# Reading the residual input earlier and tile by tile, and storing the last mask sums later

## The chip, the cores and the metric

The kernel runs on one core of one Trainium2 chip. The metric is the device time of one execution in microseconds (us). TensorE, VectorE, ScalarE and POOL (GpSimd) compute; the queues SP, ACT (ScalarE's) and POOL issue the transfers between the chip's HBM and the on-chip tiles, and 16 DMA engines carry them.

## The reference

The input x has 2 images of 512 channels of 64 x 64 pixels. Two layers follow each other, and each adds its result to its own input. The first layer matters here. It takes x through a group norm; a 3 x 3 depthwise convolution, a layer norm over channels and a GELU then give, by two matrices, an offset (2 x 9 x 16 values a pixel) and a softmax mask (9 x 16). A projection of the normalised x is sampled bilinearly at the 9 displaced points of each of 16 channel groups, weighted by the mask and summed; a last 512 x 512 matrix and a bias give the value that is added to x:

```python
x = x + _L0_conv_ref(_gn(x), ...)   # deformable convolution
x = x + _L1_conv_ref(_gn(x), ...)   # four parallel convolutions, sorted by score
```

The x that is added is the input itself, not the normalised one.

## The kernel before

The channels lie in 4 tiles of 128 partitions. H holds one image with a border of one pixel (4 tiles of 66 x 66 per partition). It first holds x, is normalised in place, and so x has to be read a second time for the residual sum.

For each image the first layer has two stages, with a barrier of all engines behind each.

The cells stage runs over 8 chunks of 8 image rows. In a chunk TensorE does the depthwise convolution of two channel tiles and VectorE that of the other two, TensorE the projection and the offset matrix, ScalarE the copies and functions. VectorE then sums the products of tent functions and mask into `cell_acc`, 7 x 7 cell weights for each pixel and group, nine products per chunk. Between these sums it works on the layer norm of the next chunk: `variances` (line 1557 on) asks POOL for a power (`inverse_root`, line 655), and `centre` (line 1564) waits for it. SP stores `cell_acc` to the DRAM tensor `cell_d` with 28 DMAs (`store_cells`, line 432). When they have landed POOL clears `cell_acc` for the next chunk (line 675), and VectorE's next sums wait for that. The last chunk's sums can only be stored once the stage is over.

The sample stage runs over 8 units: half h of the image's rows (32), quarter q of its columns (16). A unit has 8 steps k. Each step multiplies projected pixels (`p_ring`) by cell weights (`w_ring`, 4 slots, so step k + 4 reuses the slot of step k); TensorE sums all into four banks (lines 1191 and 1194). The cell weights of a step are loaded by `load_weights` (line 400), block 0 by SP and block 1 by ACT, the sources by SP (`load_sources`, line 409). The first four slots and unit 0's sources are loaded ahead of the barrier. ScalarE copies the four banks out when a unit is done (line 906), and its loads for the next unit stand behind these copies on its own queue. TensorE applies the last matrix to unit u inside unit u + 1 (line 1165), and VectorE adds the result to x in H (`residual`, line 1653). It waits once for each half of x, `res_x[h]`, before units 0 and 4. POOL stores the sum to `mid_d` (`store_x1`, line 443): the upper half behind unit 3, most of the lower half behind unit 6.

Behind the barrier of the cells stage each queue begins so: SP loads the upper half of x into H (line 567, four DMAs of 1 MB) and stores half of the last mask sums (14 DMAs), then loads weights for steps 4 to 7 of unit 0; ACT stores the other half (14 DMAs), then loads weights; POOL loads the lower half of x (line 682, four DMAs of 1 MB). Half h = 1 waits for the last mask sums (`cell_last`).

Of the kernel before, what the change touches and what calls it, by code (L numbers as in the profile page):

```python
# [32 lines left out]
CT = C // P  # L33
ROWS = 8
PX = ROWS * SIDE
CHUNKS = SIDE // ROWS
# [5 lines left out]
TILES = PX // P  # L42
# [21 lines left out]
UNITS_S = QUARTERS * HALVES  # L64
# [9 lines left out]
DW_PE = 2  # L74
# [100 lines left out]
def conv_preact_program(nc, x, chan, in_w, in_b, wom, bom, out_w, w31, wmain_o, w33_o, w1_o, wa_o,  # L175
                        bn, fuse, score, score_col, consts, out):
    with ExitStack() as ctx:
# [3 lines left out]
        def sem(name):  # L181
            return ctx.enter_context(nc.semaphore(name))
# [93 lines left out]
        l0w_in, hc_ready = sem("l0w_in"), sem("hc_ready")  # L276
        dw_done, y2_done, stat_ps, musq_done, ln_done, gelu_done = (sem(s) for s in ("dw_done", "y2_done", "stat_ps", "musq_done", "ln_done", "gelu_done"))
# [3 lines left out]
        dwd_ready, dw_ps, dw_sb = sem("dwd_ready"), sem("dw_ps"), sem("dw_sb")  # L281
        cell_out, cell_last, zero_d_out = sem("cell_out"), sem("cell_last"), sem("zero_d_out")
# [4 lines left out]
        step_done, bank_done = sem("step_done"), sem("bank_done")  # L287
        s_ready = sem("s_ready")
        outw_in, flag_ps, flag_ready, far_ready = sem("outw_in"), sem("flag_ps"), sem("flag_ready"), sem("far_ready")
        res_x = [sem(f"res_x{k}") for k in range(HALVES)]  # L290
# [29 lines left out]
        def after_far(per_step, count):  # L320
# [10 lines left out]


        (w_ring, p_ring, _, out_w_sb, s_buf) = views(
            [W_SLOTS, 2, KWIN, BLOCK * GROUPS], [KSTEPS, C], [13824], [CT, C], [CT, PX])
        assert W_SLOTS * W_TILE + KSTEPS * C == 15360
# [33 lines left out]
        def led(count):  # L369

            return count + 1

        def held(eng, semaphore, value):

            eng.wait_ge(semaphore, value)
            eng.sem_inc(passed, 1)

        def barrier(eng, k):

            eng.drain().then_inc(phase_done, 1)  # L380
            eng.wait_ge(phase_done, 5 * k)

        def image_rows(d, h):

            return [d.rearrange("(t p) f -> t p f", p=P)[t].rearrange("p (y x) -> p y x", y=SIDE)[:, h * HALF:(h + 1) * HALF]
                    for t in range(CT)]

        def map_rows(h):
            return [H4[:, t, 1 + h * HALF:1 + (h + 1) * HALF, 1:SIDE + 1] for t in range(CT)]

        def load_weights(eng, h, q, k, block):

            slot = k % W_SLOTS
            for r in range(source_rows(k)):
                lo, hi = rows_of(k, r)
                src = bass.AP(tensor=cell_d.tensor,
                              offset=h * (HALF * W_R) + q * (2 * BLOCK * W_X) + ((KROWS * k + r) * W_R + block * (BLOCK * W_X) + lo * W_I + (WIN - 1) * W_J),
                              ap=[[W_X - W_J, REACHED], [W_I, hi - lo], [1, BLOCK * GROUPS]])
                at = r * KCOLS + block * BLOCK
                eng.dma_start(w_ring[at:at + REACHED, slot, block, r + lo:r + hi, :], src).then_inc(w_in[slot], 16)  # L400

        def load_sources(eng, h, q, part):

            for r in range(KROWS):
                steps = [k for k in range(4 * part, 4 * part + 4) if r < source_rows(k)]
                src = bass.AP(tensor=proj_d.tensor,
                              offset=h * (HALF * PCOLS * C) + q * (QUARTER * C) + (KROWS * 4 * part + r) * (PCOLS * C),
                              ap=[[C, KCOLS], [KROWS * PCOLS * C, len(steps)], [1, C]])
                eng.dma_start(p_ring[r * KCOLS:(r + 1) * KCOLS, steps[0]:steps[0] + len(steps), :], src).then_inc(p_in[part], 16)
# [7 lines left out]
        def slot_free(eng, done, k, wait):  # L417

            if k >= W_SLOTS:
                wait(eng, step_done, done * (KSTEPS - 1) + (k - W_SLOTS + 1))  # L420
            elif k == W_SLOTS - 1:
                wait(eng, bank_done, done * CT)
            else:
                wait(eng, step_done, done * (KSTEPS - 1) + (k + W_SLOTS + 1 - (KSTEPS - 1)))

        def store_cells(eng, c, tiles, out_of):
            for k in tiles:
                for dy in range(WIN):
                    at = (2 * k + dy) * W_R + (WIN - 1 - dy) * W_I + (WIN - 1) * W_J
                    dst = bass.AP(tensor=cell_d.tensor, offset=c * (ROWS * W_R) + at,  # L430
                                  ap=[[W_X, P], [W_X - W_J, WIN], [1, GROUPS]])
                    eng.dma_start(dst, cell_acc[:, :, dy, k * GROUPS:(k + 1) * GROUPS]).then_inc(out_of, 16)  # L432
# [17 lines left out]
        def ph(n, k):  # L450
            return 2 + 5 * n + k
# [5 lines left out]
        def _(sp):  # L457
# [49 lines left out]
            for n in range(IMAGES):  # L507
# [55 lines left out]
                barrier(sp, ph(n, PH_CELLS))  # L563


                for dst, src in zip(map_rows(0), image_rows(x[n], 0)):
                    sp.dma_start(dst, src).then_inc(res_x[0], 16)  # L567
                store_cells(sp, CHUNKS - 1, range(TILES // 2), cell_last)

                def unit_loads(h, q, first, done):  # L570
                    for k in range(first, KSTEPS):
                        if k == 0:
                            sp.wait_ge(step_done, done * (KSTEPS - 1) + (4 - (KSTEPS - 1)))
                            load_sources(sp, h, q, 0)
                        if k == 4 and first == 0:
                            sp.wait_ge(bank_done, done * CT)
                            load_sources(sp, h, q, 1)
                        slot_free(sp, done, k, waits)
                        load_weights(sp, h, q, k, 0)

                unit_loads(0, 0, W_SLOTS, n * UNITS_S)
                with sp.Fori(1, QUARTERS) as q:
                    unit_loads(0, q, 0, q + n * UNITS_S)
                sp.wait_ge(cell_out, led(CELLS_OUT * (n + 1) * (CHUNKS - 1)))
# [9 lines left out]
                with sp.If(flag > 0):  # L594
                    with sp.Fori(0, CHUNKS) as c:
# [3 lines left out]
                        with sp.Fori(0, TILES) as k:  # L599
                            with sp.Fori(0, GROUPS) as g:  # L600
# [3 lines left out]
                                for r in range(2):  # L604
                                    src = bass.AP(tensor=proj_d.tensor, offset=g * GC + ((BEFORE + r) * PCOLS + BEFORE) * C,
                                                  ap=[[C, SIDE], [2 * PCOLS * C, SIDE // 2], [1, GC]])
                                    sp.dma_start(f_x[r * SIDE:(r + 1) * SIDE], src).then_inc(far_w[n], 16)
                                sp.wait_ge(far_sb[n], led(it + 1))
                                dst = bass.AP(tensor=samp_d.tensor, offset=g * (GC * PIXELS) + c * PX + k * P,
                                              ap=[[PIXELS, GC], [1, P]])  # L610
# [33 lines left out]
        def _(pool):  # L644
# [7 lines left out]
            def inverse_root(v, width, k):  # L652

                pool.wait_ge(pow_asked, k)
                pool.tensor_tensor(v, v, K[:, K_POWER:K_POWER + 1].to_broadcast([P, width]), ALU.pow).then_inc(pow_done, 1)
# [5 lines left out]
            for n in range(IMAGES):  # L661
# [7 lines left out]

                inverse_root(var[:, :], TILES, POW_IMAGE * n + 3)  # L670
                pool.memset(cell_acc, 0.0).then_inc(cell_zero, 1)
                with pool.Fori(1, CHUNKS) as c:
                    inverse_root(var[:, :], TILES, c + (POW_IMAGE * n + 3))
                    held(pool, cell_out, c * CELLS_OUT + led(n * (CHUNKS - 1) * CELLS_OUT))
                    pool.memset(cell_acc, 0.0).then_inc(cell_zero, 1)  # L675

                pool.wait_ge(xp_ps, led(TILES * CHUNKS * (n + 1)))
                pool.wait_ge(om_ready, led(CHUNKS * (n + 1)))
                pool.memset(w_ring, 0.0).then_inc(w_zero, 1)
                barrier(pool, ph(n, PH_CELLS))  # L680
                for dst, src in zip(map_rows(1), image_rows(x[n], 1)):
                    pool.dma_start(dst, src).then_inc(res_x[1], 16)
                store_x1(pool, n, 0, 0, 4, range(CT), n * UNITS_S + 4, x1_out)
                store_x1(pool, n, 1, 0, 3, range(CT), n * UNITS_S + 7, x1_out)
# [76 lines left out]
        def _(act):  # L761
# [26 lines left out]
            for g in range(GROUPS_W):  # L788
# [3 lines left out]
                u, ky = g // 3, g % 3  # L792
                src = ps[:, g % 4, 0:CT * P if u < UNITS_A or u >= UNITS else MT * P]
# [22 lines left out]
            for n in range(IMAGES):  # L816
# [77 lines left out]
                barrier(act, ph(n, PH_CELLS))  # L894


                store_cells(act, CHUNKS - 1, range(TILES // 2, TILES), cell_last)

                def unit(h, q, first, done):
                    for k in range(first, KSTEPS):  # L900
                        slot_free(act, done, k, held)
                        load_weights(act, h, q, k, 1)
                    held(act, o_ps, done * CT + CT)
                    for ct in range(CT):
                        act.wait_ge(bank_done, done * CT + (ct + 1))
                        act.activation(s_buf[:, ct, :].rearrange("p (r b q) -> p b r q", b=2, q=BLOCK),  # L906
                                       ps[:, ct, :].rearrange("p (b r q) -> p b r q", b=2, q=BLOCK), ACT.Copy).then_inc(s_ready, 1)

                unit(0, 0, W_SLOTS, n * UNITS_S)
                with act.Fori(1, QUARTERS) as q:  # L910
                    unit(0, q, 0, q + n * UNITS_S)
                act.wait_ge(cell_out, led(CELLS_OUT * (n + 1) * (CHUNKS - 1)))
# [1098 lines left out]
```

## Time and profile before

| | |
|---|---|
| median of 3 runs | 2828.34 us (2825.21 to 2828.7) |
| profiled execution | 2829.22 us, span 2827.4 us, mean granted TensorE clock 0.872 |
| TensorE busy | 2148.5 us, 76% of the span |
| VectorE busy | 1620.1 us, 57% |
| ScalarE busy | 569.9 us, 20% |
| POOL busy | 360.1 us, 13% |
| cells stage of image 0 ends | 728.5 us after the span's start |
| cells stage of image 1 ends | 2071.6 us |

The shares are means over stages that differ: VectorE is nearly always busy in the cells stages and seldom in the sample stages. A chain of waits goes back from the last instruction to what released each one. A row of a stretch (a window) gives its two moments and its length, then the busy time and number of instructions of TensorE (PE), its weight loads (PEld), VectorE (DVE), ScalarE (ACT) and POOL, then TensorE's granted clock as a share of full speed, the DMA share and GB/s; the DMA share is that of the 16 engines and can exceed 1 where packets overlap. In a timeline a bracket tells how long the engine was idle before a line and what released it; "issue" stands for a wait that the profile doesn't name. SPq, ACTq and PEq are the queues (sequencers) of the engines.

### The profile page before, as it was taken

Reading aid. Unit: us, or ns where it says so; the run is one execution under the profiler, and the core shown is the slowest. Engines: PE = TensorE matmul, PEld = TensorE weight load, DVE = VectorE, ACT = ScalarE, POOL = GpSimd, SP = SyncE. Lnnn points to the kernel's source line nnn. Section 1 sums busy time; section 2 is a strip of 40 time slices with the busy share of each in tenths; the row PEclk is TensorE's granted clock in tenths of the full one; section 3 lists DMA queues with packets and bytes.
Section 4 is the critical chain, followed back from the end, with each engine's and each line's share of the span. In section 5 each row is a group of like instructions: output and inputs, shape, how many; then the busy total and the mean of one; then the engine's idle time right before and its main releaser. Section 6 shows DMA issues by size and latency. Waiting matters only on the chain.

```text
span 2827.4 us, 31479 instructions
## 1 busy us (share of the span) xinstructions
PE 2148.5 (76%) x9514; PEld 1162.4 (41%) x9514; DVE 1620.1 (57%) x1950; ACT 569.9 (20%) x641; POOL 360.1 (13%) x311
## 2 busy tenths in 40 slices
PE   1779999994169686897975999999416868689797
PEld 1743433331024233386462343333103424338646
DVE  7537999998301012757283799999830101275725
ACT  0214334432000000200112433443200000020011
POOL 0020000012000001304013000001200000131402
PEclk9879999997578798899997999999757978899999
DMA  9241555545986866303151123333497686630301
GB/s 282 109 148 44 126 108 104 103 112 119 171 132 116 170 117 114 133 19 122 41 140 47 33 50 56 59 57 66 73 171 135 117 167 112 109 141 21 120 24 49
DMA packets 624222, 292.51 MB, mean 103 GB/s; under 512 B 466979, under 2 KB 572451, under 8 KB 620425
## 3 DMA queue, kind: packets, MB, share of 16 engines
q1 hardware_dynamic: 507065, 205.93, 33.9%
q0 software_dynamic: 16400, 57.16, 7.5%
q10 hardware_dynamic: 100672, 28.38, 6.8%
q8 instruction: 43, 0.70, 0.1%
q14 instruction: 42, 0.34, 0.0%
HBM read 190.83 MB, written 129.41 MB: 113 GB/s over the span
## 4 chain that ended last, share of the span: by engine, by line
PE 42%; DVE 21%; issue 11%; SPq 11%; DMA 8%; POOL 3%; ACTq 2%; ACT 1%; POOLq 0%; DVEq 0%
PE ps L1289 10%; SPq L432 9%; DVE R L1611 9%; PE ps L1165 8%; PE ps L1265 8%; PE ps L1194 7%; DMA R<-cell_d 4%; DVE R L1606 3%; PE ps L1110 2%; SPq L567 2%; ACTq L400 2%; DMA cell_d<-R 2%; POOL R L675 1%; DMA mid_d<-H 1%; DVE R L1565 1%
## 5 line engine op out<-in xcount | busy, mean ns | idle before, releaser
L1653 DVE SCALAR_TENSOR_TENSOR H<-ps,chan_sb,H 128x512 f32 x64 | 48.1, 752 | 674.8 <-PE ps L1165 674.8
L1289 PE MATMUL ps<-R 128*128 128x256 f32 x1728 | 380.1, 382 | 22.4 <-DVEq L1800 22.4
L1194 PE MATMUL ps<-R 110*32 110x176 f32 (+4 forms) x4096 | 276.3, 433 | 125.7 <-DMA R<-cell_d 125.7
L1289 PEld LDWEIGHTS ps<-R 128*128 128x128 f32 x1728 | 331.0, 192 | 72.6 <-DVEq L1800 23.6
L1110 PE MATMUL ps<-H,R 128*128 (+1 forms) x576 | 253.5, 599 | 33.8 <-POOL R L667 33.8
L1606 DVE TENSOR_TENSOR R<-R 128x1600 f32<-128x1600 f32 x144 | 261.1, 1822 | 27.0 <-POOL R L675 23.1
L1265 PE MATMUL ps<-H,R 128*128 x512 | 230.4, 612 | 53.7 <-issue 28.7
L1611 DVE TENSOR_TENSOR R<-R 128x1600 f32<-128x1600 f32 x144 | 261.8, 1818 | 0.5
L1149 PE MATMUL ps<-R 128*128 128x432 f32 x512 | 219.3, 593 | 55.6 <-ACT R L850 55.6
L1194 PEld LDWEIGHTS ps<-R 110*32 110x32 f32 (+1 forms) x4096 | 147.4, 135 | 267.0 <-DMA R<-cell_d 131.3
L1124 PE MATMUL ps<-R 128*128 128x512 f32 x512 | 245.9, 625 | 0.0
L1165 PE MATMUL ps<-R 128*128 128x512 f32 x512 | 231.9, 612 | 3.3 <-ACT R L906 3.3
L1191 PE MATMUL ps<-K,H 1*128 1x512 bf16 x64 | 38.5, 602 | 217.6 <-DVEq L380 110.7
L906 ACT ACTIVATE R<-ps 128x512 f32<-128x512 f32 x64 | 33.0, 603 | 790.7 <-PE ps L1194 790.7
L1110 PEld LDWEIGHTS ps<-H,R 128*128 128x128 f32 x576 | 110.3, 192 | 171.4 <-issue 171.4
L1149 PEld LDWEIGHTS ps<-R 128*128 128x128 f32 x512 | 108.7, 216 | 168.3 <-issue 99.4
L1265 PEld LDWEIGHTS ps<-H,R 128*128 128x128 f32 x512 | 99.2, 195 | 182.6 <-issue 182.6
L1548 DVE SCALAR_TENSOR_TENSOR R<-H,chan_sb,R 128x512 f32<-128x512 f32 x256 | 172.0, 747 | 0.0
L1124 PEld LDWEIGHTS ps<-R 128*128 128x128 f32 x512 | 102.6, 203 | 140.7 <-issue 140.5
L1165 PEld LDWEIGHTS ps<-R 128*128 128x128 f32 x512 | 99.7, 198 | 129.9 <-issue 126.2
L707 POOL DMA_INDIRECT out<-R,jobidx x64 | 77.6, 1213 | 439.6 <-DVEq L1868 361.9
L1789 DVE SCALAR_TENSOR_TENSOR R<-R 128x1056 f32<-128x1056 f32 (+2 forms) x96 | 71.7, 794 | 104.5 <-PE ps L1289 60.7
(192 smaller groups left out, 2140.4 us busy)
## 6 DMA issues: line engine op xcount, KB each, us to landing
cell_d<-zero_d SPq DMA_DIRECT2D x18, 1568.0 KB, 12.0
cell_d<-R SPq DMA_DIRECT2D x420, 56.0 KB, 3.1
R<-proj_d SPq DMA_DIRECT2D x128, 176.0 KB
R<-cell_d SPq DMA_DIRECT2D x416, 49.0 KB
R<-cell_d ACTq DMA_DIRECT2D x416, 49.0 KB
proj_d<-R SPq DMA_DIRECT2D x134, 128.0 KB, 2.2
H<-in_x SPq DMA_DIRECT2D x8, 2048.0 KB, 21.9
om_d<-R SPq DMA_DIRECT2D x16, 864.0 KB, 3.6
```

The source lines that it names most:

```text
L432: eng.dma_start(dst, cell_acc[:, :, dy, k * GROUPS:(k + 1) * GROUPS]).then_inc(out_of, 16)
L707: pool.indirect_dma_start(out=out, out_offset=bass.IndirectOffsetOnAxis(ap=jobidx[:, slot, n:n + 1], axis=0), in_=rbuf[:, slot, :], in_off ...
L1110: ins = pe.matmul(ps[:, DW_BANKS[t], :], dwd[:, t, tap, :], H4[:, t, bass.ds(c * ROWS + tap // 3, ROWS), tap % 3:tap % 3 + SIDE], start=(t ...
L1124: pe.matmul(bank, hc[:, t, k * P:(k + 1) * P], in_w_sb[:, t, :], start=(t == 0), stop=False)
L1149: ins = pe.matmul(om_bank(k), y[:, t, k * P:(k + 1) * P], wom_sb[:, t, :], start=(t == 0), stop=(t == CT - 1))
L1165: ins = pe.matmul(ps[:, 4 + o, :], out_w_sb[:, t, o * P:(o + 1) * P], s_buf[:, t, :], start=(t == 0), stop=(t == CT - 1))
L1194: ins = pe.matmul(ps[j * GC:(j + 1) * GC, ct, :].rearrange("p (b f) -> p b f", b=2)[:, :, lo * BLOCK:hi * BLOCK], p_ring[0:rows, k, g * GC ...
L1265: ins = pe.matmul(ps[:, 2 * s + m, :], w, src[:, t, bass.ds(row + ky, ROWS), kx:kx + SIDE], start=(q == 0), stop=(q == len(ts) - 1))
L1289: ins = pe.matmul(ps[:, a % 4, half * QPX:(half + 1) * QPX], u[:, at:at + P], v[:, t, :, kx:kx + SIDE], start=(k == 0), stop=(k == 3 * til ...
L1548: ins = dve.scalar_tensor_tensor(out=dst, in0=src, scalar=w, in1=dst, op0=ALU.mult, op1=ALU.add)
L1606: chain.did(dve.tensor_tensor(prod[:, q % 2], tx, u, ALU.mult))
L1611: return dve.tensor_tensor(acc, acc, prod[:, q % 2], ALU.add)
```

## The change

The upper half of x is loaded in the cells stage, by POOL instead of SP: behind the memset for chunk 5, with waits for the depthwise work and the copies of six chunks. The lower half's first tile is loaded at the start of the sample stage as before, and its next three tiles each wait for the end of one more unit (`bank_done`). The two stores of the last mask sums move behind unit 0's part of their queues; on ACT that is behind its copies out of unit 0's banks.

```diff
--- before.py
+++ after.py
@@ -563,10 +563,6 @@
                 barrier(sp, ph(n, PH_CELLS))
 
 
-                for dst, src in zip(map_rows(0), image_rows(x[n], 0)):
-                    sp.dma_start(dst, src).then_inc(res_x[0], 16)
-                store_cells(sp, CHUNKS - 1, range(TILES // 2), cell_last)
-
                 def unit_loads(h, q, first, done):
                     for k in range(first, KSTEPS):
                         if k == 0:
@@ -579,6 +575,7 @@
                         load_weights(sp, h, q, k, 0)
 
                 unit_loads(0, 0, W_SLOTS, n * UNITS_S)
+                store_cells(sp, CHUNKS - 1, range(TILES // 2), cell_last)
                 with sp.Fori(1, QUARTERS) as q:
                     unit_loads(0, q, 0, q + n * UNITS_S)
                 sp.wait_ge(cell_out, led(CELLS_OUT * (n + 1) * (CHUNKS - 1)))
@@ -669,16 +666,30 @@
 
                 inverse_root(var[:, :], TILES, POW_IMAGE * n + 3)
                 pool.memset(cell_acc, 0.0).then_inc(cell_zero, 1)
-                with pool.Fori(1, CHUNKS) as c:
+                LOWER = CHUNKS // 2 + 2
+
+                def clear(c):
                     inverse_root(var[:, :], TILES, c + (POW_IMAGE * n + 3))
                     held(pool, cell_out, c * CELLS_OUT + led(n * (CHUNKS - 1) * CELLS_OUT))
                     pool.memset(cell_acc, 0.0).then_inc(cell_zero, 1)
 
+                with pool.Fori(1, LOWER) as c:
+                    clear(c)
+                upper = n * CHUNKS + LOWER
+                pool.wait_ge(dw_ps, DW_PE * upper)
+                pool.wait_ge(dw_done, upper)
+                pool.wait_ge(hc_ready, upper)
+                for dst, src in zip(map_rows(0), image_rows(x[n], 0)):
+                    pool.dma_start(dst, src).then_inc(res_x[0], 16)
+                with pool.Fori(LOWER, CHUNKS) as c:
+                    clear(c)
                 pool.wait_ge(xp_ps, led(TILES * CHUNKS * (n + 1)))
                 pool.wait_ge(om_ready, led(CHUNKS * (n + 1)))
                 pool.memset(w_ring, 0.0).then_inc(w_zero, 1)
                 barrier(pool, ph(n, PH_CELLS))
-                for dst, src in zip(map_rows(1), image_rows(x[n], 1)):
+                for u, (dst, src) in enumerate(zip(map_rows(1), image_rows(x[n], 1))):
+                    if u:
+                        pool.wait_ge(bank_done, (n * UNITS_S + u) * CT)
                     pool.dma_start(dst, src).then_inc(res_x[1], 16)
                 store_x1(pool, n, 0, 0, 4, range(CT), n * UNITS_S + 4, x1_out)
                 store_x1(pool, n, 1, 0, 3, range(CT), n * UNITS_S + 7, x1_out)
@@ -894,8 +905,6 @@
                 barrier(act, ph(n, PH_CELLS))
 
 
-                store_cells(act, CHUNKS - 1, range(TILES // 2, TILES), cell_last)
-
                 def unit(h, q, first, done):
                     for k in range(first, KSTEPS):
                         slot_free(act, done, k, held)
@@ -907,6 +916,7 @@
                                        ps[:, ct, :].rearrange("p (b r q) -> p b r q", b=2, q=BLOCK), ACT.Copy).then_inc(s_ready, 1)
 
                 unit(0, 0, W_SLOTS, n * UNITS_S)
+                store_cells(act, CHUNKS - 1, range(TILES // 2, TILES), cell_last)
                 with act.Fori(1, QUARTERS) as q:
                     unit(0, q, 0, q + n * UNITS_S)
                 act.wait_ge(cell_out, led(CELLS_OUT * (n + 1) * (CHUNKS - 1)))
```

## Rows read from the trace of the kernel before

**Rows 1.** Page, chain that ended last: shares of the span by line

```profile
PE ps L1289 10%; SPq L432 9%; DVE R L1611 9%; PE ps L1165 8%; PE ps L1265 8%; PE ps L1194 7%; DMA R<-cell_d 4%; DVE R L1606 3%; PE ps L1110 2%; SPq L567 2%; ACTq L400 2%; DMA cell_d<-R 2%; POOL R L675 1%; DMA mid_d<-H 1%; DVE R L1565 1%
```

**Rows 2.** Stretches, image 0, units 0, 1, 4, 5: interval, length, busy by engine

```profile
728.59:803.97 75.38, 19.01 (x260) 9.80 (x261) 0.00 (x0) 2.06 (x4) 6.89 (x4) 0.59 1.08 177
803.97:845.21 41.24, 33.72 (x293) 15.68 (x293) 5.79 (x8) 2.06 (x4) 0.00 (x0) 0.87 0.74 124
...
926.11:979.23 53.12, 33.37 (x293) 15.19 (x293) 5.79 (x8) 2.07 (x4) 6.74 (x4) 0.79 0.82 172
979.23:1019.72 40.49, 33.15 (x292) 15.79 (x293) 5.79 (x8) 2.07 (x4) 0.00 (x0) 0.88 0.70 123
```

**Rows 3.** Chain of waits, unit 0 of image 0: start us, us, what

```profile
746.18 11.30 SPq L567
...
785.31 2.85 DMA R<-cell_d
```

**Rows 4.** Timelines of the engines, image 0: start, us, engine, line, operation, count

```profile
728.56 28.92 SPq L567 DMA_DIRECT2D H<-in_x  x4
728.56 46.50 ACTq L432 DMA_DIRECT2D cell_d<-R  x14
728.83 5.19 POOL L682 DMA_DIRECT2D H<-in_x  x3 [23.60 <-DVEq L380]
...
732.00 7.85 PE L1194 MATMUL ps<-R 110*32 110x80 f32 x104
...
757.52 25.86 SPq L432 DMA_DIRECT2D cell_d<-R  x14
760.41 1.70 POOL L682 DMA_DIRECT2D H<-in_x  x1 [26.40 <-issue]
...
788.21 7.75 PE L1194 MATMUL ps<-R 110*32 110x176 f32 x128 [48.35 <-DMA R<-cell_d]
...
796.40 0.34 ACTq L400 DMA_DIRECT2D R<-cell_d  x1
...
803.97 0.60 PE L1191 MATMUL ps<-K,H 1*128 1x512 bf16 x1 [8.01 <-DMA R<-cell_d]
```

**Rows 5.** Timeline of TensorE, image 1: first matmuls of units 0 and 1

```profile
2071.71 0.60 PE L1191 MATMUL ps<-K,H 1*128 1x512 bf16 x1 [55.99 <-DVEq L380]
...
2147.74 0.60 PE L1191 MATMUL ps<-K,H 1*128 1x512 bf16 x1 [8.10 <-DMA R<-cell_d]
```

**Rows 6.** Timelines in the cells stage: POOL's first power, then chunk 5

```profile
205.86 1.04 POOL L655 TENSOR_TENSOR var<-var,K 128x4 f32<-128x4 f32 x1 [31.98 <-DVE var L1560]
...
566.39 2.72 POOL L675 MEMSET R<- 128x3136 f32 x1 [46.98 <-DMA cell_d<-R]
580.43 2.51 POOL L655 TENSOR_TENSOR var<-var,K 128x4 f32<-128x4 f32 x1 [11.32 <-DVE var L1560]
583.73 0.68 DVE L1564 TENSOR_TENSOR R<-var,K 128x512 f32<-128x512 f32 x1
...
608.76 18.01 SPq L432 DMA_DIRECT2D cell_d<-R  x28
```

**Rows 7.** Stretches: loading x for image 1, cells stage; page's DMA issues

```profile
1416.00:1422.00 6.00, 6.00 (x29) 5.27 (x28) 3.47 (x6) 0.69 (x1) 0.00 (x0) 1.00 1.01 218
570.00:590.00 20.00, 17.18 (x33) 6.72 (x32) 19.76 (x15) 3.08 (x4) 2.51 (x1) 0.83 0.11 26
...
proj_d<-R SPq DMA_DIRECT2D x134, 128.0 KB, 2.2
```

**Rows 8.** POOL's loads of x (line 682): landing times, timeline of image 1

```profile
DMA to landing us min/median/max: 10.4/18.7/28.8
...
2071.96 5.24 POOL L682 DMA_DIRECT2D H<-in_x  x3 [23.61 <-DVEq L380]
2104.60 1.69 POOL L682 DMA_DIRECT2D H<-in_x  x1 [27.40 <-issue]
```

**Rows 9.** Line 700, indirect loads: duration ns min/median/max, first and last start

```profile
L700 POOL DMA_INDIRECT R<-mid_d,jobidx x64: 1017/1058/2003, 1141.0 to 2806.4; - x64
```

## The prediction, made before the changed kernel was run

> **What bounds the kernel now.** I read the page's chain first, its list by line. Among matmuls and sums stand two entries that do no arithmetic: the SP queue's issues of line 432 (9% of the span) and of line 567 (2%, some 57 us) [rows 1]. Line 567 is the load that the change moves. Next come the stretches of the sample stage, cut at each unit's first matmul. Unit 1 takes 41.24 us; unit 0 takes 75.38 us, in which TensorE is busy for 19.01 us [rows 2]. Then the chain inside unit 0: it runs through SP's issues of the upper residual (the last tile alone 11.30 us) and fourteen stores of cells to a load of cell weights, issued at 785.31 and landed 2.85 us later, where the matmuls go on [rows 3]. The timeline shows the price: TensorE waits 48.35 us ahead of step 4 for R<-cell_d, and meanwhile SP issues four residual tiles (28.92 us) and 14 stores (25.86 us), ACT 14 stores (46.50 us), POOL the four lower tiles [rows 4]. The second image repeats it, with 76.03 us from the first matmul of unit 0 (2071.71) to that of unit 1 (2147.74) [rows 5]. So this stretch is bound by queues filled ahead of unit 0's remaining loads, and by transfers: the DMA share of unit 0 is 1.08, that of unit 1 is 0.74 [rows 2].
>
> **The change, part by part, for one image.** Time 0 is the release of the barrier, 728.56.
>
> *Unit 0 loses the queue ahead of its loads.* SP has then only the 18 loads of steps 4 to 7 to issue, ACT likewise, each as soon as its slot is free. Steps 0 to 3 take 11.3 us (to 739.85) [rows 4]. In unit 1, where nothing stands ahead of these loads, TensorE is busy for 33.72 of 41.24 us, and what is left is no more than one boundary wait such as the 8.01 us ahead of it; so steps 4 to 7 do not wait [rows 2, 4]. I put 1.0 us for POOL's first lower tile running beside the loads. Steps 4 to 7 take 7.75 us at the lower clock (granted 0.59 in this unit) [rows 2, 4]. ScalarE's queue goes on 0.4 us after their end (795.96 to 796.40) [rows 4].
>
> *The stores of the last mask sums now stand behind unit 0.* SP's 14 are issued once step 3 has freed the last slot, with 8 us of matmuls and the eviction still ahead, so they lie mostly beside work; if they last as long as ACT's, they share ACT's price below. ACT's 14 come after its evictions and ahead of all its loads for unit 1: they are on the path. The nearest row is the cells stage, 28 such stores on SP in 18.01 us, 0.64 us each [rows 6]: 14 x 0.64 = 9.0 us. The other end is 46.50 us for the same fourteen beside 8 MB of residual [rows 4]. I take 9.0, since here, as in the cells stage, the stores are the main traffic; 46.5 is kept for a rival. The loads of unit 1 then need what they need now, 7.6 us from the first issue to the first matmul (796.40 to 803.97) [rows 4]. Nobody waits early for the stores: their reader is unit 4.
>
> *The lower half goes one tile at a time.* Tile 1 starts at the barrier, tiles 2, 3 and 4 when units 0, 1 and 2 have finished, which is just when ScalarE issues the loads that the next unit waits for. The rows show what POOL's transfers do to a unit: in unit 4 it stores 4 MB of x1, and the unit takes 53.12 us where the next takes 40.49 [rows 2]. That is 12.6 us for 4 MB, 3.1 us a tile. The bounds are 0 (more traffic can't shorten a wait for a load) and a full tile time, 1.05 MB at 218 GB/s, which the load of x into H reaches at a DMA share of 1.01 [rows 7]: 4.8 us. I take 3.1: tile 2 delays unit 1, tiles 3 and 4 add 6.3 us to units 2 and 3. Their reader is again unit 4.
>
> So unit 1 begins at 11.3 + 1.0 + 7.75 + 0.4 + 9.0 + 7.6 + 3.1 = 40.2 us, where the mean of the two images is 75.7: **35.5 us saved**, of which 6.3 go to tiles 3 and 4.
>
> *The upper half in the cells stage.* POOL first waits for six chunks' depthwise work and flat copies; when it comes there the sums of chunk 5 are under way, so this is long done and the waits cost nothing. The four DMAs follow the memset of 566.39 directly, at 569.11. Behind them on POOL stands the power for chunk 6's variance (580.43 now); for it waits VectorE's line 1564 (583.73), and behind that are the remaining sums, SP's 28 stores and the next memset, a cycle that I take to have no spare time [rows 6]. Three issues cost 5.19 us [rows 4] and are done by 574.3. The fourth starts only when the third has landed: in the second image POOL's issues began at 2071.96, the third so at 2075.4; its landing is the longest of the line, 28.8 us, which ends at 2104.2; the fourth began at 2104.60, after 27.40 us of "issue" [rows 8]. In the cells stage the DMA engines are nearly idle (share 0.11 from 570 to 590) [rows 7], so I take 218 GB/s: 569.11 + 1.7 for the first descriptors + 3 x 4.8 + 1.6 until the landing is known (a 128 KB store lands after 2.2 us [rows 7], 0.6 of it transfer at that rate) = 586.9. With 0.3 to react and 1.7 for the fourth issue POOL is free at 588.9. By then VectorE stands still, and the power takes 1.04 us, not the 2.51 that it takes beside a running VectorE [rows 6]. Line 1564 then starts at about 590.2, **6.5 us late**. The bounds are 0 (the third lands in time) and 19.9: a fourth issue 31.6 us after the first, as in unit 0 (728.83 to 760.41 [rows 4]).
> The Trainium skill ("DMA: Bandwidth & Descriptors", section "Anatomy of one DMA — SWDGE (gpsimd) path") prices a DMA from this queue at about 2.0 us plus its bytes at 436 GB/s; an estimate from that page has three tiles landed in some 9 us and POOL free in time, which gives rival 1's sum. The trace does not agree for the load into H: 218 GB/s at a share of 1.01 [rows 7].
>
> *The sum.* 35.5 - 6.3 - 6.5 = 22.7 us an image, 45.4 for both. The profiled execution took 2829.22 us (span 2827.4), 0.03% above the median of 2828.34; 2829.2 - 45.4 gives **2784 us**.
>
> **The rivals.**
> 1. *No hold in the cells stage.* If the third tile lands by about 579, the power is in time: 2 x (35.5 - 6.3) = 58.4, so 2771 us. For it: idle DMA engines, and POOL's faster power when VectorE pauses. Against it: no row in which this load exceeds 218 GB/s.
> 2. *A long hold.* POOL's power takes 2.4 times as long beside a running VectorE [rows 6]. If the issues are shut out in the same way until VectorE itself stops at line 1564 (583.7), then 17.8 us of transfers, 0.3, 1.7 and 1.1 follow: 604.6, a stall of 21, near the upper bound of 19.9. 2 x (35.5 - 6.3 - 21) = 16.4, so 2813 us. Against it: POOL's 64 indirect issues of the second layer, where VectorE works too, take 1.06 us in the median and 2.00 at most [rows 9], a hold of one instruction and not of a stretch.
> The Trainium skill ("SBUF — State Buffer", section "Who interferes with whom") has a VectorE instruction with two SBUF inputs contend with a GpSimd instruction that reads SBUF, not with one that only writes it. For the power, which reads, the trace agrees (1.04 against 2.51 us [rows 6]); by the rule's second half rival 2 would not occur, and no row shows that half.
> 3. *The transfers bind, not the queues.* Unit 0 has a DMA share of 1.08 [rows 2]. If it is bytes that fill its 75 us, taking 6 of 8 tiles away saves 6 x 4.8 = 29.0, and tiles 3 and 4 return at full price, 9.7: 29.0 - 9.7 - 6.5 = 12.8, so 2804 us. For it: shares above 1. Against it: SP had not issued the loads that TensorE waits for before its stores ended at 783.38 [rows 4].
> 4. *Slower: the stores give it all back.* If ACT's 14 stores take 46.5 us again, now between units 0 and 1, with SP's 14 and tile 2 in the same DMA engines, unit 1 begins 37.5 us later: 35.5 - 37.5 - 6.3 - 6.5 = -14.8, so 2859 us. It decides above 9.0 + 22.7 = 31.7 us, 2.3 us a store. For it: that row, and SP's 14 at 25.86. Against it: both were measured against 8 MB, of which one tile is left, and the cells stage pays 0.64 us a store.
> 5. *The change does not shorten the wait.* Then TensorE would wait ahead of step 4 for something that the change leaves in place. The sources and the first four slots are loaded ahead of the barrier and the residual is first read in unit 1, so I see nothing: 2829 us, a part of the chance for no change.
>
> **How the numbers follow.** The forecast, with its own range of 2764 to 2802, has 0.54; rival 1 0.14, rival 2 0.12, rival 3 0.09, rival 4 0.07, rival 5 and other sums near zero 0.04. About 0.2%, 5.7 us, is what a measurement of this kernel tells from no change. The first four are faster by more than that, together 0.89, of which 0.02 go to slower for a long hold and bound transfers at once: 0.87 faster, 0.04 same, 0.09 slower. The range for 8 in 10 runs from 2758 (39 us saved in unit 0, 3 lost after) to 2815, which holds rivals 1 to 3 at their centres and leaves out rivals 4 and 5 and half of rival 2's spread.
>
> **What would show it.** Right: the wait ahead of step 4 falls from 48.35 us to a few; ACT's 14 stores stand between units 0 and 1 and last about 9 us; unit 1 starts some 40 us after unit 0; units 2 and 3 grow by about 3; in the cells stage the load of the upper half starts right behind chunk 5's memset, its fourth issue follows some 12 us of "issue", and line 1564 then waits 6 to 7 us for POOL, once an image. Wrong: a wait ahead of step 4 that stays above 20, stores of over 31 us between the units, or line 1564 without a wait (rival 1) or with one near 20 (rival 2).

## The result, and the profile after

The changed kernel takes 2815.69 us in the median against 2828.68 us before; the ratio is 0.9952 with a 95% interval of 0.994 to 0.9964. By the ratio that is faster by 13.6 us (10 to 17), where 45 were forecast, and the median lies 0.7 us above the range of 2758 to 2815. The first image of the profiled execution shows where it went. The page's chain has lost SP's residual load, and ACT's stores have come in its place (compare [rows 1]):

```profile
PE ps L1299 10%; DVE R L1621 8%; PE ps L1175 8%; PE ps L1275 8%; PE ps L1204 7%; SPq L432 7%; DMA R<-cell_d 5%; DVE R L1616 3%; PE ps L1120 2%; ACTq L400 2%; DMA cell_d<-R 2%; DMA mid_d<-H 2%; ACTq L432 1%; POOL R L674 1%; DVE R L1575 1%
```

The stretches of units 0, 1 and 2 (interval, length, busy time by engine, TensorE's clock, DMA share, GB/s; before: [rows 2]):

```profile
734.81:788.96 54.15, 19.59 (x260) 8.95 (x261) 0.00 (x0) 2.06 (x4) 3.41 (x2) 0.69 0.98 155
788.96:832.95 43.99, 32.96 (x292) 16.37 (x293) 5.79 (x8) 2.06 (x4) 1.68 (x1) 0.85 0.55 106
832.95:876.64 43.69, 32.97 (x292) 14.91 (x293) 5.79 (x8) 2.06 (x4) 1.69 (x1) 0.85 0.75 139
```

Unit 0 fell from 75.38 to 54.15 us and not to 40.2; units 1 and 2 grew by about 3 us each, as forecast. (In the second image unit 0 fell from 76.03 to 52.02 us, and units 1 and 2 grew by 4.8 and 3.8.) TensorE's timeline around the two places where it waits for cell weights, then the queues' (before: [rows 4]; lines 1204, 1201 and 400 are the same code as 1194, 1191 and 400 before):

```profile
747.60 2.70 PE L1204 MATMUL ps<-R 110*32 110x176 f32 x32 [1.45 <-DMA R<-cell_d]
...
788.96 0.60 PE L1201 MATMUL ps<-K,H 1*128 1x512 bf16 x1 [32.29 <-DMA R<-cell_d]
832.95 0.60 PE L1201 MATMUL ps<-K,H 1*128 1x512 bf16 x1 [11.03 <-DMA R<-cell_d]
...
738.85 8.59 SPq L400 DMA_DIRECT2D R<-cell_d  x18
747.49 14.44 SPq L432 DMA_DIRECT2D cell_d<-R  x14
762.27 5.68 SPq L409 DMA_DIRECT2D R<-proj_d  x5
768.22 10.45 SPq L400 DMA_DIRECT2D R<-cell_d  x20
...
756.73 0.51 ACTq L432 DMA_DIRECT2D cell_d<-R  x1
757.27 0.59 ACTq L432 DMA_DIRECT2D cell_d<-R  x1
757.89 21.78 ACTq L432 DMA_DIRECT2D cell_d<-R  x12
780.09 36.36 ACTq L400 DMA_DIRECT2D R<-cell_d  x38
```

The wait of 48.35 us ahead of step 4 is gone (1.45). But ahead of unit 1 TensorE now waits 32.29 us where it waited 8.01, since ACT issues its 14 stores from 756.73 to 779.67: 22.9 us where the sum had 9.0. In the cells stage, POOL's and VectorE's timelines (before: [rows 6]):

```profile
565.80 2.71 POOL L674 MEMSET R<- 128x3136 f32 x1 [46.98 <-DMA cell_d<-R]
568.46 5.19 POOL L683 DMA_DIRECT2D H<-in_x  x3
587.17 1.70 POOL L683 DMA_DIRECT2D H<-in_x  x1 [13.52 <-issue]
588.87 1.05 POOL L652 TENSOR_TENSOR var<-var,K 128x4 f32<-128x4 f32 x1
...
589.96 0.69 DVE L1574 TENSOR_TENSOR R<-var,K 128x512 f32<-128x512 f32 x1 [6.74 <-POOL var L652]
```

The fourth tile waits 13.52 us, the power comes behind it, and VectorE stands for 6.74 us. So the first image gains 75.38 - 54.15 = 21.2 us at unit 0, loses 2.8 and 3.2 at units 1 and 2 and 6.7 in the cells stage: 8.5 us. Twice that is 17, the upper end of what the timings show. The span of this execution fell by only 7.2 us, because in the second image the last store of x1 took long (chain of waits, first and second image, after and then before):

```profile
1107.40 16.32 DMA mid_d<-H
...
2442.81 26.13 DMA mid_d<-H
```

```profile
1115.59 16.27 DMA mid_d<-H
...
2460.43 15.57 DMA mid_d<-H
```

Up to these stores the changed kernel is ahead by 8.2 us in the first image and by 17.6 in the second; the second store itself loses 10.6. In the profiles of the ten kernels below it took 16.2 to 16.4 us in the first image and anything from 15.6 to 26.2 in the second, whatever they changed. Why is open; it is not laid to the change.

### The profile page after: what moved, and what is told of

Its sections match the earlier page's. It is cut to its first block, busy times and chain, and to the rows that moved or that the text cites. A ratio compares the mean times of both kernels' runs of the same rounds, so it can differ in the third digit from the quotient of the medians.

```text
span 2820.2 us, 31485 instructions
## 1 busy us (share of the span) xinstructions
PE 2149.0 (76%) x9514; PEld 1160.2 (41%) x9514; DVE 1620.6 (57%) x1950; ACT 569.9 (20%) x641; POOL 369.6 (13%) x319
## 4 chain that ended last, share of the span: by engine, by line
PE 42%; DVE 21%; issue 12%; DMA 9%; SPq 7%; ACTq 4%; POOL 3%; ACT 1%; POOLq 0%; DVEq 0%
PE ps L1299 10%; DVE R L1621 8%; PE ps L1175 8%; PE ps L1275 8%; PE ps L1204 7%; SPq L432 7%; DMA R<-cell_d 5%; DVE R L1616 3%; PE ps L1120 2%; ACTq L400 2%; DMA cell_d<-R 2%; DMA mid_d<-H 2%; ACTq L432 1%; POOL R L674 1%; DVE R L1575 1%
```

## The experiments

Two theories of the missing 28 to 32 us were tested. *Shared engines*: a store costs about 0.6 us of the DMA engines when nothing runs beside it, and at the boundary of units 0 and 1 SP's stores, SP's sources and loads for unit 1, and tile 2 run beside ACT's. *Own cost*: ACT's queue needs 1.6 us a store anywhere. "The first theory" and "the second theory" below are these two. The runs went on several chips; each ratio is to the kernel before on the same chip.

**1. The fourth upper tile moved behind chunk 6's memset.**

```diff
-                for dst, src in zip(map_rows(0), image_rows(x[n], 0)):
+                top = list(zip(map_rows(0), image_rows(x[n], 0)))
+                for dst, src in top[:3]:
                     pool.dma_start(dst, src).then_inc(res_x[0], 16)
-                with pool.Fori(LOWER, CHUNKS) as c:
-                    clear(c)
+                clear(LOWER)
+                for dst, src in top[3:]:
+                    pool.dma_start(dst, src).then_inc(res_x[0], 16)
+                clear(LOWER + 1)
```

> Only the upper half's fourth tile moves, behind the memset for chunk 6, so that POOL never has to wait for room before the power of chunk 6. Theory 'hold': in the changed kernel line 1574 of VectorE waited 6.74 us for POOL, once an image, and all of it reached the end of the stage (the first cells stage ended 6.3 us later than before). Then the wait goes, the stage ends near 728.5 us again, and the time is 2 x 6.7 = 13 us below the changed kernel: about 2802 us (0.991 of the kernel before). Rival 'absorbed': the wait is given back later in the stage or in the sample stage, and the time stays near 2816 (0.995).

Measured: 2805.65 us, ratio 0.9912 (0.9882 to 0.9942), 10 us below the changed kernel where 13 were expected; the two intervals just touch. VectorE's wait is gone, and the sample stage of the first image starts at 727.46 instead of 734.81. Of these 7.35 us 0.6 were there before the hold (chunk 5's memset starts at 565.21 instead of 565.80), so the hold was real, and all of its 6.7 us reached the barrier of this image.

**2. Both queues' last stores moved into unit 1, behind the loads of step 5** (in `unit_loads` and `unit`; unit 1 taken out of the loop):

```diff
                         load_weights(act, h, q, k, 1)
+                        if stores and k == 5:
+                            store_cells(act, CHUNKS - 1, range(TILES // 2, TILES), cell_last)
...
-                store_cells(act, CHUNKS - 1, range(TILES // 2, TILES), cell_last)
-                with act.Fori(1, QUARTERS) as q:
+                unit(0, 1, 0, 1 + n * UNITS_S, True)
+                with act.Fori(2, QUARTERS) as q:
```

> SP's and ACT's last stores of cells move from the boundary of units 0 and 1 into unit 1, behind the loads of step 5, where TensorE has 15 us of the last matrix ahead of it. Theory 'order': the 32.3 us wait ahead of unit 1 is made of the 23 us in which ACT issues 14 stores ahead of its loads; it falls to 11, like the two boundaries behind it that also carry a tile, and unit 1 grows by 0 to 6 us because the stores outlast their cover. The time falls by 2 x (15 to 21): 2774 to 2786 us (0.981 to 0.985). Rival 'bytes': the DMA engines are full there (share 1.09), so what unit 1 gains at its start it loses at step 6 and at the next boundary, 15 us or more, and the time stays within 10 us of the changed kernel, 2806 to 2816 (0.992 to 0.995).

Measured: 2793.68 us, ratio 0.9867 (0.9822 to 0.9911), between the two. TensorE's waits in units 1 and 2, and ACT's stores:

```profile
765.19 0.60 PE L1205 MATMUL ps<-K,H 1*128 1x512 bf16 x1 [9.66 <-DMA R<-cell_d]
772.33 2.54 PE L1208 MATMUL ps<-R 110*32 110x160 f32 x32 [3.22 <-DMA R<-cell_d]
804.93 2.78 PE L1208 MATMUL ps<-R 110*32 110x128 f32 x64 [5.00 <-DMA R<-cell_d]
818.27 0.60 PE L1205 MATMUL ps<-K,H 1*128 1x512 bf16 x1 [10.55 <-DMA R<-cell_d]
...
777.16 19.70 ACTq L432 DMA_DIRECT2D cell_d<-R  x14
```

The wait ahead of unit 1 fell from 32.29 to 9.66 us: the order on ACT's queue made it. But 28 stores on two queues took 19.7 us, longer than the 15 us of the last matrix that were to cover them, and unit 1 grew from 44.0 to 53.1 us (765.19 to 818.27).

**3. The residual as changed, the stores left where they were** (ahead of unit 0's loads on both queues; ACT's part of the edit).

```diff
+                store_cells(act, CHUNKS - 1, range(TILES // 2, TILES), cell_last)
+
                 def unit(h, q, first, done):
...
                 unit(0, 0, W_SLOTS, n * UNITS_S)
-                store_cells(act, CHUNKS - 1, range(TILES // 2, TILES), cell_last)
```

> The residual as in the changed kernel, the last stores where the kernel before has them: ahead of unit 0's remaining loads on both queues. This is the residual's part of the change alone. Theory 'shared engines': a store costs what the traffic beside it makes it cost; with only tile 1 and the other queue's stores beside them, ACT's 14 take 14 to 20 us instead of 46.5, of which steps 0 to 3 cover 11; TensorE waits 10 to 14 us ahead of step 4, the boundary wait returns to 11, and unit 1 starts 40 to 45 us after unit 0 instead of 54: 2796 us (0.988), so that moving the stores was a loss beside leaving them. Rival 'own cost': a store issued by ACT costs 1.7 us or more wherever it stands; ACT's 14 take 24 us or more, the wait ahead of step 4 is 18 or more, and the time is within 6 us of the changed kernel (0.993 to 0.997).

Measured: 2806.67 us, ratio 0.991 (0.9882 to 0.9939). ACT's stores took 20.0 us, the upper end of what the first theory said. The wait ahead of step 4 was 16.44, and unit 1 starts 46.4 us after unit 0 instead of 54.2, both longer than the first theory said and shorter than the second; the time is 9 us below the changed kernel and 11 above the first theory's. The residual's part alone is worth more than the whole change.

**4. Only SP's 14 stores moved into unit 1.** The edit is that of run 2, on SP alone.

> Only SP's 14 stores move into unit 1; ACT's stay between units 0 and 1. Theory 'shared engines': ACT's stores took 23.3 us because until 762 they shared the DMA engines with SP's stores and after that with SP's sources and weights and tile 2; without SP's stores, SP's loads move ahead of them and ACT's 14 take 13 to 17 us; the wait ahead of unit 1 falls from 32 to 22 to 26, and the time is 12 to 20 us below the changed kernel: 2796 to 2804 us (0.988 to 0.991). Rival 'own cost': they take 22 us or more again, 2813 to 2818 us (0.994 to 0.996).

Measured: 2805.16 us, ratio 0.9918 (0.9882 to 0.9954); ACT's stores took 21.7 us (756.70 to 778.38), nearly what the second theory said, while the wait ahead of unit 1 fell to 26.17 us and the time lies close to what the first theory said. But SP's sources and loads had moved to 747.95 and after, so other traffic had taken the place of the stores removed, and the run tells less than it was meant to.

**5. All 28 stores on ACT, at the start of the stage.**

```diff
-                store_cells(sp, CHUNKS - 1, range(TILES // 2), cell_last)
...
+                store_cells(act, CHUNKS - 1, range(TILES), cell_last)
...
-                store_cells(act, CHUNKS - 1, range(TILES // 2, TILES), cell_last)
```

> As the run with the stores first, but all 28 last stores are issued by ACT and none by SP. Theory 'shared engines': a store of 896 pieces of 64 B costs about 0.70 us of the DMA engines that both queues share (28 on two queues took 20.0 us), so 28 on one queue take 18 to 21 us and the wait ahead of step 4 stays at 15 to 18 us. Rival 'own cost': ACT's queue needs 1.4 us a store; 28 take 38 to 42 us and the wait grows to 34 or more.

Measured (one execution): 2819.45 us; 28 stores in 29.72 us, 1.06 each, and a wait of 22.79 us ahead of step 4. Neither expectation holds; that one queue also has a pace of its own is not excluded, since the same 28 took 20.0 us on two queues (run 3), where SP's loads did not run beside them. But a store on ACT cost 1.06 us here and 1.64 in the changed kernel, which a fixed cost of the queue can't do.

**6. Only the stores moved, the residual as before** (SP's part of the edit to the kernel before; ACT's is the same on its queue).

```diff
-                store_cells(sp, CHUNKS - 1, range(TILES // 2), cell_last)
...
                 unit_loads(0, 0, W_SLOTS, n * UNITS_S)
+                store_cells(sp, CHUNKS - 1, range(TILES // 2), cell_last)
```

> The kernel before with only the stores moved behind unit 0; both halves of the residual as before, so that with this run each part of the change stands alone. Theory 'shared engines': the 8 MB and the 28 stores need the same time of the DMA engines in whatever order; the wait ahead of step 4 falls from 48 to 25 to 32 us (SP's four tiles are still ahead of its loads), the wait ahead of unit 1 grows from 8 to 20 to 30, and unit 1 starts 70 to 78 us after unit 0: 2823 to 2834 us (0.998 to 1.002). Rival 'order': the stores go beside work there, and unit 1 starts 60 us after unit 0: 2798 us (0.989).

Measured: 2839.56 us, ratio 1.0039 (1.0015 to 1.0063): slower. The waits are 35.80 us ahead of step 4 and 23.89 ahead of unit 1, and unit 1 starts 78.95 us after unit 0 (before: 75.38). With runs 3 and 6 each part stands alone: the residual's part 0.991, the stores' part 1.0039, both together 0.9952.

**7. Tiles 2 to 4 of the lower half one unit later.**

```diff
-                        pool.wait_ge(bank_done, (n * UNITS_S + u) * CT)
+                        pool.wait_ge(bank_done, (n * UNITS_S + u + 1) * CT)
```

> The changed kernel with tiles 2, 3 and 4 of the lower half each one unit later, so that none of them shares the boundary of units 0 and 1 with the stores. Theory 'shared engines': the boundary loses a full tile time, 4.8 us: the wait ahead of unit 1 is 26 to 28.5 us instead of 32.3, ACT's 14 stores take 18 to 20 us instead of 23, the wait ahead of unit 2 stays near 11, that ahead of unit 4 grows from 6.7 to 11. Rival 'own cost': ACT's stores take 22 to 24 us again and the wait ahead of unit 1 is 30 or more.

Measured (one execution): 2816.37 us; ACT's stores took 19.2 us (755.10 to 774.30), 3.7 less, as the first theory said, but the wait ahead of unit 1 only fell to 30.05, as the second said. The waits ahead of units 2, 3 and 4 are 12.05, 11.44 and 10.93: a tile costs the boundary that it meets.

**8 and 9. ACT's stores by themselves, and beside SP's loads alone.** Both have run 4's and run 7's edits; run 8 (label e9) also holds SP's loads for unit 1 back:

```diff
                 unit_loads(0, 0, W_SLOTS, n * UNITS_S)
+                sp.wait_ge(cell_last, CELLS_OUT * n + 16 * (TILES // 2) * WIN)
```

> A measurement of ACT's 14 stores by themselves, at the boundary of units 0 and 1: SP's stores go into unit 1, tile 2 a unit later, and SP's loads for unit 1 wait until ACT's 14 have landed. Theory 'shared engines': with nothing beside them they take what SP's take in the cells stage, 0.64 us each, 9 us in all (up to 11); the value that the prediction used is then right for stores alone and wrong beside other traffic. Rival 'own cost': ACT's 14 take 15 us or more even so.

> The same, but SP's sources and loads for unit 1 are not held back, so that they alone run beside ACT's 14 stores. Theory 'shared engines': the loads add 5 to 10 us to the 9 to 11 of the run before, 15 to 19 us in all, where SP's stores and tile 2 are not there at all. Rival 'own cost': the same length in both runs, within 2 us.

Measured (one execution each): 2807.18 and 2802.26 us. ACT's timeline by itself, then beside SP's loads:

```profile
754.86 0.43 ACTq L432 DMA_DIRECT2D cell_d<-R  x1
755.32 0.58 ACTq L432 DMA_DIRECT2D cell_d<-R  x1
755.93 7.51 ACTq L432 DMA_DIRECT2D cell_d<-R  x12
```

```profile
757.93 0.47 ACTq L432 DMA_DIRECT2D cell_d<-R  x1
758.43 0.65 ACTq L432 DMA_DIRECT2D cell_d<-R  x1
759.11 15.15 ACTq L432 DMA_DIRECT2D cell_d<-R  x12
```

By themselves the 14 stores take 8.6 us (754.86 to 763.44), 0.61 each. Beside SP's sources and weights they take 16.3 us (757.93 to 774.26), with tile 2 as well 21.7 (run 4), with SP's stores but without tile 2 19.2 (run 7), with both 22.9 (the changed kernel). The second image repeats the order: 8.6, 15.6, 22.2, 21.0 and 22.5 us. The last step is not resolved: in run 1, whose boundary is that of the changed kernel, the stores take 24.6 and 21.4 us. The stretches of these stores: alone, beside the loads, and in the changed kernel, from first issue to last:

```profile
754.86:763.44 8.58, 0.00 (x0) 0.00 (x0) 0.00 (x0) 1.53 (x4) 0.00 (x0) 0.72 0.68 81
```

```profile
757.93:774.26 16.33, 0.00 (x0) 0.00 (x0) 0.00 (x0) 1.51 (x4) 0.00 (x0) 0.58 0.88 142
```

```profile
756.73:779.67 22.94, 0.00 (x0) 0.00 (x0) 0.00 (x0) 1.52 (x4) 1.68 (x1) 0.58 1.09 168
```

The DMA share goes from 0.68 to 0.88 to 1.09. So the length of the stores is set by the traffic beside them, on other queues, and not by a fixed cost of ACT's queue. That the 16 DMA engines are what the queues share is read from these shares and not shown apart from anything else on the way; and the share alone does not give the length, as the stores took 19.2 us at 1.25 (run 7) and 21.7 at 0.97 (run 4). Holding SP's loads back doesn't pay: the wait ahead of unit 1 is 23.24 us with it and 20.82 without, as SP's loads are then late.

**10. What the runs point to, together.** The fourth upper tile as in run 1; 14 of the last stores in unit 1 and 14 in unit 2, 7 on each queue, behind the loads of step 5; tiles 2 to 4 of the lower half in the middle of units 1 to 3 (ACT's and POOL's parts of the edit; SP's is like ACT's):

```diff
-                        pool.wait_ge(bank_done, (n * UNITS_S + u) * CT)
+                        pool.wait_ge(step_done, (n * UNITS_S + u) * (KSTEPS - 1) + 2)
...
+                        if k == 5:
+                            store_cells(act, CHUNKS - 1, stores, cell_last)
...
-                store_cells(act, CHUNKS - 1, range(TILES // 2, TILES), cell_last)
-                with act.Fori(1, QUARTERS) as q:
-                    unit(0, q, 0, q + n * UNITS_S)
+                unit(0, 1, 0, 1 + n * UNITS_S, (2,))
+                unit(0, 2, 0, 2 + n * UNITS_S, (3,))
+                unit(0, 3, 0, 3 + n * UNITS_S)
```

> Everything that the runs so far point to: the upper half's fourth tile behind chunk 6's memset (no hold of POOL), 14 of the last stores behind step 5's loads in unit 1 and 14 in unit 2 (7 on each queue), and tiles 2 to 4 of the lower half issued behind step 1 of units 1 to 3, where TensorE has 15 us of the last matrix ahead of it. Theory 'shared engines': 14 stores (10 us) and a tile (4.8 us) fit under these 15 us, so the waits ahead of units 1, 2 and 3 fall to 6 to 8 us, those inside the units stay under 3, unit 1 starts 27 to 30 us after unit 0, and against the changed kernel 6.7 + 25 + 6 - 2 = 36 us an image go: 2744 us, 2735 to 2760 (0.967 to 0.976). Rival: the slots overflow and the waits come back ahead of steps 6 and 4 and of the next units, 10 us or more an image: 2765 us or more (0.978 or more).

Measured: 2754.97 us, ratio 0.9721 (0.969 to 0.9752), 76 us below the kernel before on the same chip (2830.77) and the fastest of all. Its units 0, 1 and 2, and the waits ahead of units 1, 2 and 3:

```profile
727.79:757.23 29.44, 19.27 (x261) 9.54 (x261) 0.00 (x0) 2.07 (x4) 1.73 (x1) 0.79 0.90 163
757.23:799.92 42.69, 33.33 (x292) 15.43 (x293) 5.79 (x8) 2.06 (x4) 1.68 (x1) 0.86 1.10 157
799.92:844.28 44.36, 33.72 (x292) 15.23 (x293) 5.79 (x8) 2.06 (x4) 1.68 (x1) 0.81 1.07 160
```

```profile
757.23 0.60 PE L1208 MATMUL ps<-K,H 1*128 1x512 bf16 x1 [8.46 <-DMA R<-cell_d]
799.92 0.60 PE L1208 MATMUL ps<-K,H 1*128 1x512 bf16 x1 [8.41 <-DMA R<-cell_d]
844.28 0.60 PE L1208 MATMUL ps<-K,H 1*128 1x512 bf16 x1 [8.11 <-DMA R<-cell_d]
```

Unit 1 starts 29.44 us after unit 0. Units 1 and 2 remain 1.5 and 3.8 us above their length in the kernel before (41.24 and 40.53), where neither stores nor a tile ran in them; their DMA share is 1.10 and 1.07. The run carries three edits at once, so what the split of the stores is worth by itself is not shown.

## Why the prediction was wrong, step by step

- *Unit 0 loses the queue ahead of its loads*: the wait ahead of step 4 fell from 48.35 to 1.45 us, with 0.59 and 0.24 inside the next steps, where 1.0 in all was put. But the stores' place in the queues had no share in the gain: with the residual as before (run 6) moving them only shifted part of the wait to the start of unit 1, which came no sooner. What the first image gained at unit 0 came from the residual.
- *ACT's 14 stores between the units*: the step that failed. The place was right, the size was not: 9.0 us in the sum, 22.9 measured (22.5 in the second image), which is 13.9 of the 14.0 us by which unit 1 starts too late (54.15 against 40.2); the other terms' small misses cancel. The row of 0.64 us a store came from a stretch where the stores had the DMA engines nearly to themselves (86 GB/s in all, about what 28 stores of 56 KB make in 18.01 us). Runs 8 and 9 and the changed kernel show what it is worth elsewhere: 0.61 alone, 1.17 beside SP's loads, 1.64 at the boundary. The prediction said that at the boundary too "the stores are the main traffic". They weren't: SP's stores still ran, and SP's sources and weights for unit 1 and tile 2 were on their way at the same time. In the sum SP's stores and loads lay "beside work" and so cost nothing, and the engines that both queues use were counted as free. Of its signs, 9 us for right and over 31 for wrong, neither came: 22.9 lies between.
- *Tiles 3 and 4 at their boundaries*: 2.8 and 3.2 us measured in the first image, 4.8 and 3.8 in the second, 3.1 each forecast. Tile 2 was counted as 3.1 of its own; with it ACT's stores are 5.4 us longer in run 4 than in run 9, and 3.7 longer in the changed kernel than in run 7.
- *POOL's hold in the cells stage*: 6.74 us measured, 6.5 forecast, for the reason given: the fourth issue waits until the third tile has landed. Run 1 returns it. The load moved three tiles in 18.7 us from the first issue to the fourth (568.46 to 587.17), so the estimate from the Trainium skill's "DMA: Bandwidth & Descriptors" ("Anatomy of one DMA — SWDGE (gpsimd) path"), three tiles in some 9 us, does not hold for this load.
- *The rivals*: rival 1 and rival 2 did not occur. POOL's three issues took 5.19 us beside a running VectorE, exactly as beside an idle one [rows 4]: VectorE's two-input instructions did not hold up the issues, while the power, which reads, takes 2.51 us beside them and 1.04 without [rows 6]. If POOL's issues count as instructions that only write SBUF, that agrees with the second half of the rule in the Trainium skill's "SBUF — State Buffer" ("Who interferes with whom"). Rival 3, that the transfers bind, had more in it than its chance of 0.09. It put 29.0 us on taking six tiles away; run 3, which takes them away and leaves the stores ahead of the loads, has unit 1 start 29.0 us sooner (75.38 - 46.40; 27.5 in the second image). Whether the tiles cost by their bytes or by their place in SP's queue no run separates, since both went together. Rival 4 named the mechanism that did decide, stores that last longer beside other traffic, but with the wrong neighbours: it priced them by the 8 MB of residual and saw one tile as all that was left. Its break-even was 31.7 us; they took 22.9, so three fifths of the forecast gain went and not all.
- *The range*: its upper end, 2815, rested on rivals 2 and 3 alone. A forecast with ACT's stores at 22.9 is 2784 + 2 x 13.9 = 2812 us by the same sum. The 4 us from there to 2815.69 are less than the last store of x1 varies by, and were not traced.

## What to carry to other kernels

Price a moved transfer by what else will be in the DMA engines at its new place, on every queue, and not by what the same transfer cost where it ran alone: "beside work" on the compute engines is not "beside nothing" on the DMA engines. A set of small stores can go into the stretches in which the compute engine has work that needs no loads, behind the loads that the next step waits for and not ahead of them (run 2), and be split over several such stretches (run 10, together with two other edits). Where a queue's next issue waits for an earlier landing, put no more transfers ahead of a small urgent instruction than it takes without waiting: here three of 1 MB on POOL and not four.

## What the runs showed of the hardware that was not expected

The same 14 DMAs of 56 KB (896 pieces of 64 B each) on the same queue took 8.6, 16.3, 21.7 and 22.9 us in four profiles with different traffic beside them, and 46.5 beside 8 MB of large transfers. And the last store of x1 in the second image took between 15.6 and 26.2 us in the twelve profiles, without a pattern that the changes explain.
